# Decoder layer on one core: GpSimd takes the limited decay product in 8 of 32 channel tiles, the shared expert works on full rows, and the order and the banks are laid out anew

## The chip, the cores and the metric

The kernel runs on one core of one Trainium2 chip. The metric is the device time of one execution in microseconds (us), the median of several runs. Five engines run side by side, each with its own instruction stream in order: TensorE (PE, matmul), VectorE (DVE), ScalarE (ACT), GpSimd (POOL) and SyncE (SP, which issues most DMA transfers). They are tied by semaphores that the program waits on by hand.

## The reference

One post-norm decoder layer on 32 sequences of 64 tokens with 128 features, all in float32. Three sublayers follow each other, each with a residual and a layer norm; cut to what matters here:

```python
aiv = x @ W_aiv; a_proj, i_proj, v = split(aiv, 3)        # 1024 channels each
a = sigmoid(a_proj + decay_bias); i = sigmoid(i_proj)
input_signal = sqrt(max(1 - a*a, 1e-8)) * (i * v)
cum_decay = exp(cumsum(log(max(a, 1e-10))))               # over the 64 tokens of a sequence
weighted = input_signal / max(cum_decay, 1e-10)
h = cum_decay * cumsum(weighted)                          # the recurrence
x = layernorm(x + h @ W_mix + b_mix)
p = softmax(where(mask, q k^T / sqrt(8), -1e9)) * mask    # 16 heads of 8, over ctx
x = layernorm(x + ((p @ ctx) @ Wp.T + bp) * mask)
shared = silu(x @ sW1 + sb1) @ sW2 + sb2                  # 64 hidden features
combine = top2(sqrt(softplus(x @ routing_W.T + bias)))    # of 8 experts
routed = sum_e combine_e * (silu(x @ rW1[e] + rb1[e]) @ rW2[e] + rb2[e])
x = layernorm(x + shared + routed)
```

## The kernel before

The 2048 tokens are 16 tiles of 128, in four groups of four tiles (512 tokens, 8 sequences). The 1024 recurrence channels are 8 channel tiles of 128, so there are 32 pairs (g, ct) of group and channel tile; tile number n = 8 g + ct.

For each pair, TensorE projects three times (`project_a`, `project_i`, `project_v`, line 617, one 128x512 matmul each, recorded as two). ScalarE makes the gates: `gate_a` (sigmoid into `a_buf`), `gate_i` (sigmoid into `iv_buf`), `gate_square` (line 1194) and `gate_sqrt` (line 1200, the square root of 1 - a*a into `q_buf`). GpSimd clamps `a` between 1e-10 and 1 (`clamp`, line 361). VectorE then runs six operations:

- `gate_input` (line 1700): i * v, with v read from PSUM;
- `decay` (line 1709): a scan of the running product of `a` into `h_buf`, which begins at 1e10 in each sequence. So min(value, 1) is the factor that the clamp in the reference's division leaves;
- `root_input` (line 1718): the root times i * v, in `q_buf`;
- `limit` (line 1727): min(`h_buf`, 1) * `q_buf`, in one operation, into `q_buf`: the limited decay product of the title;
- `state` (line 1734): the scan of the recurrence, over `h_buf`.

`decay`, `root_input`, `limit` and `state` have both tensor inputs in SBUF. `mix` (line 636) multiplies each `h_buf` tile by W_mix into one bank, 8 matmuls to a group; `mix_copied`, `turn_mix`, `residual1`, the root and `normalise1` make the first norm. `q_buf` has six places (RING), which go round.

Attention works on units of half a tile: `scores` (lines 669 and 675), `score_max` (1745), `shift` (1755), `exps` (1206), `turn_probs` (687), `probs_copied` (1213), `values` (701), `attend` (1768, 1772). Its keys lie spread out in `kexp`, which SyncE fills by 16 small transfers for each pair of tiles (`spread_keys`, line 293). The experts work on chunks of 4, 4, 4, 2 and 2 tiles: `hidden` (754; for the shared expert 759), `silu` (1304), the routing in small operations (on GpSimd for the chunks 0 to 2, on VectorE for 3 and 4), `turn_cf`, `combine_copied` (1244), `spread_cf` (777), `weigh` (1936) and `experts_out` (808; for the shared expert 796), then `residual3`, the last norm and `store` (line 300, on SyncE). `late_normalise` puts the norms of the last two chunks on VectorE.

The shared expert has 64 hidden features, half of the 128 rows. Here `hidden` computes it in two matmuls, one for each half of the chunk's tokens, into the two halves of the rows, so that `silu` works on 128 rows and half of the columns; `experts_out` takes one half in its part 1 and the other behind part 2.

Nothing schedules at run time: the order of the calls in each engine's block is written out call by call, and BANKS is a table of digits that tells which of the eight PSUM banks holds each result. On TensorE each call carries `after=`, the semaphore and the count at which its bank is free. ScalarE's functions are in tables that the program loads by name (`table(...)`), wherever the next call needs another one. `warm_up` transposes the identity four times into a bank that is not read.

Of the kernel before, what the change touches and what calls it, by code (L numbers as in the profile page):

```python
# [20 lines left out]
def decoder_layer(nc, x, ctx_in, mask, w_aiv, decay_bias, w_mix, b_mix, wp, bp, routing_w,  # L21
# [5 lines left out]
    P = 128  # L27
# [22 lines left out]
    RING = 6  # L50
    KT = 2

    with ExitStack() as stack:
# [3 lines left out]
        def sem(name):  # L57
# [104 lines left out]
        sig_made, u_made, h_made = sem("sig_made"), sem("u_made"), sem("h_made")  # L162
        mix_done, mixT_made, mix_turned = sem("mix_done"), sem("mixT_made"), sem("mix_turned")
# [38 lines left out]
            "prep": "0601512727324",  # L202
            "za": "30243263261354275376132072727755",
            "zi": "13106176145354567334477614307366",
            "zv": "25543025615746144141067012542476",
            "mix": "0250",
            "turned": "2532",
            "x1": "7431",
            "scores": "07561050251453024167035331623212",
            "probs": "37572136652633325740417740644317",  # L210
            "values": "7653606417235506",
            "attn": "45531",
            "out": "30055",
            "x2": "25544",
            "logits": "26534",
            "hidden": "6417441577473606720145267",
            "cf": "34257",
            "spread": "67134645376263135347",
            "y": "11101",
# [6 lines left out]
        LATE = (3, 4)  # L226
        e, u, dlt, dg, rc = rt[1], rt[2], rt[4], rt[5], rt[6]
# [17 lines left out]
        def _(sp):  # L245
# [31 lines left out]
            for half in range(2):  # L277
                sp.dma_start(w2_sb[half * HID:(half + 1) * HID, MT, :], s_w2).then_inc(w_in, 16)
# [29 lines left out]
            spread_keys(6)  # L308
            spread_keys(7)
            store(0)  # L310
# [8 lines left out]
        def _(pool):  # L319
# [42 lines left out]

            steps_of = {"bp": 0, "b2": 0}
# [37 lines left out]
            def split_b2(part, behind):  # L401
                pool.wait_ge(w_in, 16 * 7)
# [102 lines left out]
            clamp(0, 3)  # L505
            clamp(0, 4)
            clamp(0, 5)
            clamp(0, 6)
# [1763 lines left out]
```

## Time and profile before

| what | value |
|---|---|
| median of 3 runs (lowest to highest) | 275.03 us (274.82 to 275.30) |
| the profiled execution, its own time | 276.04 us |
| span in its trace | 274.2 us |
| mean granted TensorE clock | 0.971 |
| busy: TensorE, VectorE, ScalarE, GpSimd | 251.1, 240.4, 232.5, 74.9 us |

The span runs from the first instruction to the last; 1.8 us of the execution's own time lie outside it. A TensorE that reads as busy may still wait inside: matmuls overlap, and their ends are modelled. An engine's busy share over the whole span mixes stretches with different limits, so the rows below are by stretch.

### The profile page before, as it was taken

How to read it: one execution, taken by the hardware profiler on the slowest of the kernel's cores; microseconds unless marked ns; L12 is line 12 of the kernel's file. 1: busy time of each engine (PE TensorE's matmuls, PEld its weight loads, DVE VectorE, ACT ScalarE, POOL GpSimd, SP SyncE). 2: the span in 40 equal slices, each digit the busy share in tenths (PEclk: the TensorE clock that was granted, in tenths of full speed). 3: DMA queues.
4: the chain of work that ended last, by engine and by line, in shares of the span. 5: the costliest groups of instructions: out<-in, count | busy, mean ns of one | idle time of the engine just before them, and what ended most of it. 6: DMA issues, size and time to landing. Idle time of an engine off the chain costs nothing.

```text
span 274.2 us, 4990 instructions
## 1 busy us (share of the span) xinstructions
PE 251.1 (92%) x1503; PEld 135.7 (49%) x1503; DVE 240.4 (88%) x535; ACT 232.5 (85%) x397; POOL 74.9 (27%) x139
## 2 busy tenths in 40 slices
PE   4999999997898998999999999899999798998892
PEld 3434453442253464454535673454557263775582
DVE  7399999999999999999999999999997977478553
ACT  4698998989999999999999998889973797775561
POOL 7735036220510333836600224034200034000000
PEclk9999999999999999999999999999999999997568
DMA  5899800000000000000000000000001000101001
GB/s 165 246 282 209 138 4 0 10 13 11 6 2 4 14 13 11 5 11 10 11 11 0 4 0 4 11 8 1 16 8 39 1 2 0 42 0 41 0 1 38
DMA packets 19066, 9.53 MB, mean 35 GB/s; under 512 B 2841, under 2 KB 19040, under 8 KB 19040
## 3 DMA queue, kind: packets, MB, share of 16 engines
q1 hardware_dynamic: 18978, 9.20, 14.6%
q8 instruction: 12, 0.20, 0.3%
q14 instruction: 14, 0.11, 0.2%
q10 hardware_dynamic: 62, 0.02, 0.0%
HBM read 7.11 MB, written 1.05 MB: 30 GB/s over the span
## 4 chain that ended last, share of the span: by engine, by line
PE 49%; ACT 23%; DVE 15%; issue 10%; DMA 1%; DVEq 0%; ACTq 0%
PE bank L617 16%; PE bank L808 6%; PE bank L687 4%; PE bank L701 4%; PE bank L636 4%; DVE h_buf L1709 3%; PE bank L675 3%; PE bank L754 2%; PE bank L796 2%; DVE q_buf L1727 2%; ACT q_buf L1200 2%; ACT probT L1213 2%; DVE smax L1745 2%; DVE h_buf L1734 2%; ACT r L1268 2%
## 5 line engine op out<-in xcount | busy, mean ns | idle before, releaser
L617 PE MATMUL bank<-xT,waiv_sb 128*128 128x512 f32 x192 | 95.4, 616 | 3.5 <-ACT iv_buf L1184 1.8
L361 POOL TENSOR_SCALAR a_buf<-a_buf 128x512 f32<-128x512 f32 x32 | 29.7, 929 | 94.8 <-ACT a_buf L1175 93.5
L617 PEld LDWEIGHTS bank<-xT,waiv_sb 128*128 128x128 f32 x192 | 33.3, 193 | 38.5 <-issue 27.8
L1709 DVE TENSOR_TENSOR_SCAN h_buf<-a_buf,restart 128x520 f32<-128x520 f32 x32 | 40.7, 1273 | 4.1 <-POOL a_buf L361 4.1
L1734 DVE TENSOR_TENSOR_SCAN h_buf<-a_buf,q_buf 128x520 f32<-128x520 f32 x32 | 39.7, 1241 | 0.0
L636 PE MATMUL bank<-h_buf,wmix_sb 128*128 128x512 f32 x64 | 33.2, 611 | 0.9 <-DVE h_buf L1734 0.9
L1745 DVE TENSOR_REDUCE smax<-bank 128x8 f32<-128x512 f32 x32 | 21.7, 681 | 3.4 <-PE bank L675 3.3
L701 PEld LDWEIGHTS bank<-v,probT 128*64 128x64 f32 x512 | 17.3, 137 | 12.7 <-issue 10.1
L1175 ACT ACTIVATE a_buf<-bank,vec 128x512 f32<-128x512 f32 x32 | 21.4, 688 | 2.6 <-PE bank L617 2.3
L1727 DVE SCALAR_TENSOR_TENSOR q_buf<-h_buf,q_buf 128x520 f32<-128x520 f32 x32 | 22.4, 703 | 0.0
L1718 DVE SCALAR_TENSOR_TENSOR q_buf<-q_buf,iv_buf 128x512 f32<-128x512 f32 x32 | 21.9, 688 | 0.4 <-ACT q_buf L1200 0.4
L1700 DVE TENSOR_TENSOR iv_buf<-bank,iv_buf 128x512 f32<-128x512 f32 x32 | 21.5, 678 | 0.8 <-PE bank L617 0.7
L1755 DVE TENSOR_TENSOR prob<-bank,smax 128x512 f32<-128x512 f32 x32 | 21.7, 682 | 0.3
L754 PE MATMUL bank<-attnT,w_sb 128*128 128x512 f32 (+1 forms) x40 | 20.3, 612 | 1.2 <-ACT attnT L1237 0.8
L1184 ACT ACTIVATE iv_buf<-bank 128x512 f32<-128x512 f32 x32 | 18.7, 596 | 2.8 <-PE bank L617 2.8
L687 PE MATMUL bank<-ident,prob 128*128 128x128 f32 x128 | 19.8, 278 | 1.3 <-ACT prob L1206 0.6
L1213 ACT ACTIVATE probT<-bank 128x512 f32<-128x512 f32 x32 | 18.8, 586 | 2.5 <-PE bank L687 2.1
L687 PEld LDWEIGHTS bank<-ident,prob 128*128 128x128 f32 x128 | 14.5, 141 | 12.8 <-issue 7.9
L1194 ACT ACTIVATE q_buf<-a_buf 128x512 f32<-128x512 f32 x32 | 19.7, 624 | 0.8 <-POOL a_buf L361 0.8
L701 PE MATMUL bank<-v,probT 128*64 128x18 f32 x512 | 19.9, 213 | 0.3 <-ACT probT L1213 0.3
L1206 ACT ACTIVATE prob<-prob 128x512 f32<-128x512 f32 x32 | 19.5, 623 | 0.7 <-DVE prob L1755 0.4
L1200 ACT ACTIVATE q_buf<-q_buf 128x512 f32<-128x512 f32 x32 | 19.0, 623 | 0.2
(220 smaller groups left out, 416.6 us busy)
## 6 DMA issues: line engine op xcount, KB each, us to landing
ctx_key<-in_ctx_dram SPq DMA_DIRECT2D x2, 1024.0 KB, 12.4
kexp<-cT SPq DMA_DIRECT2D x128, 8.0 KB
waiv_sb<-in_L_attn_W_aiv_dram SPq DMA_DIRECT2D x3, 384.0 KB, 6.2
x_nat<-in_x_dram SPq DMA_DIRECT2D x4, 256.0 KB, 6.8
ctx_nat<-in_ctx_dram SPq DMA_DIRECT2D x4, 256.0 KB, 3.8
out_dram<-r SPq DMA_DIRECT2D x3, 256.0 KB, 3.2
wmix_sb<-in_L_attn_W_mix_dram SPq DMA_DIRECT2D x1, 512.0 KB, 6.0
w_sb<-in_L_ffn_rW_dram SPq DMA_DIRECT2D x2, 256.0 KB
```

The lines of the kernel that those rows point to most:

```text
L361: nc.gpsimd.tensor_scalar(seqs(a_buf, ct), seqs(a_buf, ct), 1.0, TINY, ALU.min, ALU.max).then_inc(a_clamped, 1)
L617: nc.tensor.matmul(held(what, g * CT + ct)[:, :], waiv_sb[:, part, ct * P:(ct + 1) * P], xT[:, g * TOK:(g + 1) * TOK], start=True, stop=Tr ...
L636: nc.tensor.matmul(held("mix", g)[:, :], wmix_sb[:, ct, :], seqs(h_buf, ct), start=(ct == 0), stop=(ct == CT - 1)).then_inc(mix_done, 1)
L687: last = nc.tensor.transpose(tile(held("probs", U), p), tile(prob[u % PB], p), ident[:, :])
L701: last = nc.tensor.matmul(held("values", T)[b * S:(b + 1) * S, pair * 2 * VC:(pair + 1) * 2 * VC], probT[u % 2][:, p * P + b * S:p * P + ( ...
L754: nc.tensor.matmul(to[:, 0:CHUNKS[c][1] * P], w1_sb[:, m * P:(m + 1) * P], x2T[:, cols(c)], start=True, stop=True).then_inc(hid_ready, 1)
L1200: nc.scalar.activation(seqs(q_buf, n % RING), seqs(q_buf, n % RING), ACT.Sqrt, bias=1.0, scale=-1.0).then_inc(s_made, 1)
L1213: nc.scalar.activation(probT[u % 2][:, :], held("probs", U)[:, :], ACT.Copy).then_inc(prob_copied, 1)
L1709: nc.vector.tensor_tensor_scan(h_buf[:, ct, :], a_buf[:, ct, :], restart[:, :], 0.0, ALU.mult, ALU.add).then_inc(g_made, 1)
L1727: nc.vector.scalar_tensor_tensor(q_buf[:, qn, :], h_buf[:, ct, :], 1.0, q_buf[:, qn, :], ALU.min, ALU.mult).then_inc(u_made, 1)
L1734: nc.vector.tensor_tensor_scan(h_buf[:, ct, :], a_buf[:, ct, :], q_buf[:, n % RING, :], 0.0, ALU.mult, ALU.add).then_inc(h_made, 1)
L1745: nc.vector.tensor_reduce(smax[:, u, :], s3(held("scores", U)[:, :]), AXX, ALU.max).then_inc(max_made, 1)
```

## The change

1. Eight tiles, n = 9, 12, 15, 18, 21, 24, 27 and 30, lose their `limit` on VectorE. GpSimd does the same in two operations (`limit_aside`): the min in place in `h_buf`, and then the product into `q_buf`. `state` waits for `u_aside` in these tiles.
2. The shared expert is computed on 64 rows and all columns: one matmul in `hidden`, one silu of 64 rows, and part 1 of `experts_out` takes all tiles. `s_w2` and `s_b1` are loaded once where they were loaded twice.
3. The calls of all engines are written in another order, with another table of banks; ScalarE has 50 table loads written out where it had 55, and TensorE has three more `warm_up`s. On SyncE the first store goes ahead of the last key transfers.

```diff
         BANKS = {
-            "za": "30243263261354275376132072727755",
+            "za": "23144243623242514350005206515113",
...
+        ASIDE = (9, 12, 15, 18, 21, 24, 27, 30)
+        aside_to = lambda n: sum(k <= n for k in ASIDE)
...
-            for half in range(2):
-                sp.dma_start(w2_sb[half * HID:(half + 1) * HID, MT, :], s_w2).then_inc(w_in, 16)
+            sp.dma_start(w2_sb[0:HID, MT, :], s_w2).then_inc(w_in, 16)
...
             spread_keys(6)
+            store(0)
             spread_keys(7)
-            store(0)
...
+            def limit_aside(g, ct):
+                n = g * CT + ct
+                qn = n % RING
+                pool.wait_ge(g_made, n + 1)
+                pool.nop(nofuse=True)
+                nc.gpsimd.tensor_scalar(h_buf[:, ct, :], h_buf[:, ct, :], 1.0, None, ALU.min).then_inc(g_cut, 1)
+                pool.wait_ge(g_cut, aside_to(n))
+                pool.wait_ge(sig_made, n + 1)
+                nc.gpsimd.tensor_tensor(q_buf[:, qn, :], h_buf[:, ct, :], q_buf[:, qn, :], ALU.mult).then_inc(u_aside, 1)
...
             def hidden(c, m, after=None):
+                width = P if m < MT else HID
...
-                    wide = CHUNKS[c][1] * P // 2
-                    for half in range(2):
-                        last = nc.tensor.matmul(to[half * HID:(half + 1) * HID, 0:wide], w1_sb[:, MT * P:MT * P + HID],
-                                                x2T[:, cols(c)][:, half * wide:(half + 1) * wide], start=True, stop=True,
-                                                skip_group_check=True)
+                nc.tensor.matmul(held("hidden", c * (MT + 1) + m)[0:width, 0:CHUNKS[c][1] * P], w1_sb[:, m * P:m * P + width],
+                                 x2T[:, cols(c)], start=True, stop=True).then_inc(hid_ready, 1)
...
+                    elif part == 1:
+                        lhsT, rhs = tile(hs[0:HID, MT, cols(c)], t), w2_sb[0:HID, MT, :]
...
-                dve.wait_ge(u_made, n + 1)
+                if n in ASIDE:
+                    dve.wait_ge(u_aside, aside_to(n))
+                else:
+                    dve.wait_ge(u_made, n + 1 - aside_to(n))
```

What moved is shown at three places. The first is VectorE at the end of the recurrence, group 3; the line numbers of the two kernels differ by a few. First as it stood (`state(3,5)`, `decay(3,7)`, `root_input(3,7)`, `limit(3,6)`, `weigh(1,1)`, `state(3,6)`, `limit(3,7)`, `state(3,7)`):

```order
L1734 SCALAR_TENSOR_TENSOR h_buf<-a_buf,q_buf 128x520
L1709 SCALAR_TENSOR_TENSOR h_buf<-a_buf,restart 128x520
L1718 SCALAR_TENSOR_TENSOR q_buf<-q_buf,iv_buf 128x8x64
L1727 SCALAR_TENSOR_TENSOR q_buf<-h_buf,q_buf 128x520
L1936 TENSOR_TENSOR ctx_nat<-bank,hs 128x512
L1734 SCALAR_TENSOR_TENSOR h_buf<-a_buf,q_buf 128x520
L1727 SCALAR_TENSOR_TENSOR q_buf<-h_buf,q_buf 128x520
L1734 SCALAR_TENSOR_TENSOR h_buf<-a_buf,q_buf 128x520
```

And now, from `decay(3,6)` to `state(3,7)`:

```order
L1706 SCALAR_TENSOR_TENSOR h_buf<-a_buf,restart 128x520
L1734 SCALAR_TENSOR_TENSOR h_buf<-a_buf,q_buf 128x520
L1706 SCALAR_TENSOR_TENSOR h_buf<-a_buf,restart 128x520
L1936 TENSOR_TENSOR ctx_nat<-bank,hs 128x512
L1724 SCALAR_TENSOR_TENSOR q_buf<-h_buf,q_buf 128x520
L1734 SCALAR_TENSOR_TENSOR h_buf<-a_buf,q_buf 128x520
L1768 RECIPROCAL rden<-bank 128x16
L1772 SCALAR_TENSOR_TENSOR attn<-bank,vec,rden 128x128
L1734 SCALAR_TENSOR_TENSOR h_buf<-a_buf,q_buf 128x520
```

`limit(3,6)` is gone from between `decay(3,6)` and `state(3,6)`; a state scan, a decay scan, a weighing and one product stand there, and an `attend` stands ahead of the last state scan.

The second place is GpSimd in group 3, behind the routing of chunk 0. As it stood, two clamps, the masked values of group 2 in two halves, and so on:

```order
L469 TENSOR_TENSOR cf_rest<-cf,cf_part 128x32
L471 CAST cf_part<-cf_rest 128x4x8x3
L473 TENSOR_TENSOR cf_part<-cf_rest,cf_part 128x4x8x3
L361 TENSOR_SCALAR a_buf<-a_buf 128x8x64 x2
L488 TENSOR_TENSOR v<-ctx_key,mask_key 64x64x8 x2
L361 TENSOR_SCALAR a_buf<-a_buf 128x8x64 x2
L488 TENSOR_TENSOR v<-ctx_key,mask_key 64x64x8 x2
```

And now, from the last step of that routing on:

```order
L486 TENSOR_TENSOR cf_part<-cf_rest,cf_part 128x4x8x3
L363 TENSOR_SCALAR a_buf<-a_buf 128x8x64 x2
L371 TENSOR_SCALAR h_buf<-h_buf 128x520
L374 TENSOR_TENSOR q_buf<-h_buf,q_buf 128x520
L371 TENSOR_SCALAR h_buf<-h_buf 128x520
L374 TENSOR_TENSOR q_buf<-h_buf,q_buf 128x520
L363 TENSOR_SCALAR a_buf<-a_buf 128x8x64 x2
L371 TENSOR_SCALAR h_buf<-h_buf 128x520
L374 TENSOR_TENSOR q_buf<-h_buf,q_buf 128x520
L363 TENSOR_SCALAR a_buf<-a_buf 128x8x64 x2
L501 TENSOR_TENSOR v<-ctx_key,mask_key 64x64x8 x4
```

`limit_aside` for the tiles 21 and 24 stands in a row ahead of `clamp(3,4)`, the one for 27 ahead of the last two clamps, and the masked values of the groups 2 and 3 (four operations) come behind all clamps.

The third place is TensorE near the end, from the last transposes of probabilities to the experts of chunk 3. As it stood:

```order
L687 MATMUL bank<-ident,prob 128x128 x4
L701 MATMUL bank<-v,probT 64x18 x8
L732 MATMUL bank<-ident,r 128x128 x2
L701 MATMUL bank<-v,probT 64x18 x8
L741 MATMUL bank<-rwT,attnT 128x8 x2
L710 MATMUL bank<-ident,attn 128x128 x2
L720 MATMUL bank<-bp_bf,three 128x256
L724 MATMUL bank<-wpT,attnT 128x128 x2
L754 MATMUL bank<-attnT,w_sb 128x256 x3
L732 MATMUL bank<-ident,r 128x128 x2
L754 MATMUL bank<-attnT,w_sb 128x256
```

And now:

```order
L708 MATMUL bank<-ident,prob 128x128 x4
L753 MATMUL bank<-ident,r 128x128 x2
L708 MATMUL bank<-ident,prob 128x128 x4
L762 MATMUL bank<-rwT,attnT 128x8 x2
L722 MATMUL bank<-v,probT 64x18 x16
L731 MATMUL bank<-ident,attn 128x128 x2
L628 MATMUL bank<-ident 128x128 x4
L774 MATMUL bank<-attnT,w_sb 128x256
L741 MATMUL bank<-bp_bf,three 128x256
L745 MATMUL bank<-wpT,attnT 128x128 x2
L628 MATMUL bank<-ident 128x128 x4
L774 MATMUL bank<-attnT,w_sb 128x256 x2
```

The transposes of `ident` alone (line 628) are the second and the third of the new `warm_up`s; the first one stands just ahead of these rows. The first hidden matmul of chunk 3 goes ahead of the output projection of chunk 4.

## Rows read from the trace of the kernel before

**Rows 1.** Busy time by stretch; instructions in brackets, granted clock of TensorE, DMA share, GB/s.

```profile
core 0: us, PE busy (x) PEld busy (x) DVE busy (x) ACT busy (x) POOL busy (x), PEclk, DMA share, GB/s
...
13.70:206.00 192.30, 183.27 (x1041) 91.17 (x1040) 187.97 (x337) 181.81 (x292) 59.59 (x96) 1.00 0.14 29
206.00:248.00 42.00, 37.94 (x353) 24.68 (x351) 30.01 (x111) 30.27 (x65) 4.92 (x18) 1.00 0.05 13
248.00:255.00 7.00, 5.87 (x24) 4.06 (x24) 4.67 (x27) 4.19 (x13) 0.00 (x0) 0.75 0.14 40
255.00:265.00 10.00, 9.57 (x36) 7.68 (x36) 5.50 (x31) 5.21 (x13) 0.00 (x0) 0.50 0.00 0
```

**Rows 2.** Groups of instructions, VectorE: count, busy us, mean ns, idle before and its ender.

```profile
L1709 DVE TENSOR_TENSOR_SCAN h_buf<-a_buf,restart 128x520 f32<-128x520 f32 x32 | 40.7, 1273 | 4.1 <-POOL a_buf L361 4.1
L1734 DVE TENSOR_TENSOR_SCAN h_buf<-a_buf,q_buf 128x520 f32<-128x520 f32 x32 | 39.7, 1241 | 0.0
L1727 DVE SCALAR_TENSOR_TENSOR q_buf<-h_buf,q_buf 128x520 f32<-128x520 f32 x32 | 22.4, 703 | 0.0
L1718 DVE SCALAR_TENSOR_TENSOR q_buf<-q_buf,iv_buf 128x512 f32<-128x512 f32 x32 | 21.9, 688 | 0.4 <-ACT q_buf L1200 0.4
```

**Rows 3.** Timeline, VectorE: start us, duration us, engine, line, operation.

```profile
18.13 0.67 DVE L1727 SCALAR_TENSOR_TENSOR q_buf<-h_buf,q_buf 128x520 f32<-128x520 f32 x1
18.72 0.68 DVE L1718 SCALAR_TENSOR_TENSOR q_buf<-q_buf,iv_buf 128x512 f32<-128x512 f32 x1
...
45.88 1.22 DVE L1734 TENSOR_TENSOR_SCAN h_buf<-a_buf,q_buf 128x520 f32<-128x520 f32 x1
47.02 1.03 DVE L1727 SCALAR_TENSOR_TENSOR q_buf<-h_buf,q_buf 128x520 f32<-128x520 f32 x1
47.98 1.23 DVE L1709 TENSOR_TENSOR_SCAN h_buf<-a_buf,restart 128x520 f32<-128x520 f32 x1
```

**Rows 4.** GpSimd: the clamp's durations (min/median/max), and the group of the masked value copy.

```profile
L361 POOL TENSOR_SCALAR a_buf<-a_buf x32: 612/616/1649, 10.5 to 187.7; 128x512 f32<-128x512 f32 x32
...
L488 POOL TENSOR_TENSOR v<-ctx_key,mask_key 64x512 f32<-64x512 f32 x8 | 8.3, 1038 | 0.9 <-POOL bp_rows L376 0.2
```

**Rows 5.** Timeline, GpSimd, 43 to 47.5 us.

```profile
42.98 4.53 POOL L361 TENSOR_SCALAR a_buf<-a_buf 128x512 f32<-128x512 f32 x3 [6.02 <-ACT a_buf L1175]
```

**Rows 6.** Groups of ScalarE: silu in two shapes, one of the table loads.

```profile
L1304 ACT ACTIVATE hs<-bank,vec 128x512 f32<-128x512 f32 x12 | 7.9, 683 | 1.4 <-PE bank L754 1.3
...
L1304 ACT ACTIVATE hs<-bank,vec 128x256 f32<-128x256 f32 x11 | 4.9, 474 | 0.9 <-PE bank L759 0.8
...
L1310 ACT ACT_TABLE_LOAD x1 | 1.3, 1283 | 0.0
```

**Rows 7.** Timeline, VectorE, end of the recurrence.

```profile
202.23 0.68 DVE L1936 TENSOR_TENSOR ctx_nat<-bank,hs 128x512 f32<-128x512 f32 x1
202.83 1.23 DVE L1734 TENSOR_TENSOR_SCAN h_buf<-a_buf,q_buf 128x520 f32<-128x520 f32 x1
...
204.69 1.24 DVE L1734 TENSOR_TENSOR_SCAN h_buf<-a_buf,q_buf 128x520 f32<-128x520 f32 x1
```

**Rows 8.** Timeline, SP's queue and TensorE: last key transfers, first store, third score tile.

```profile
190.00 11.61 SPq L293 DMA_DIRECT2D kexp<-cT  x16
204.90 0.39 SPq L300 DMA_DIRECT2D out_dram<-r  x1
...
224.28 0.39 PE L669 MATMUL bank<-key_bias,ind 64*128 64x512 bf16 x2
```

**Rows 9.** The chain that ended last, in order of time: start us, us, what.

```profile
257.85 0.72 PE bank L796 x2
...
258.91 0.85 PE bank L808 x4
```

**Rows 10.** Timeline, ScalarE, chunk 3 of the experts.

```profile
251.99 1.28 ACT L1634 ACT_TABLE_LOAD   x1
...
254.99 0.39 ACT L1244 ACTIVATE cfT<-bank 81x256 bf16<-81x256 f32 x1
```

More of the change, by code:

```diff
@@ new lines, in _ @@
+            turn_x1(2, after=(hw_made, 4))
+            project_i(3, 7, after=(attn_made, 8))
+            out_proj(1, after=(attn_made, 7))
+            project_a(3, 7, after=(attnT_made, 2))
+            scores(2, 0, after=(res_made[3], 1), second=(i_made, 32))
+            mix(3, 0, after=(a_made, 32))
+            scores(2, 1, after=(x1T_made, 3), second=(res_made[2], 2))
+            scores(2, 2, after=(i_made, 31), second=(iv_made, 30))
+            mix(3, 1)
+            turn_x2(1, after=(a_made, 31))
@@ new lines, in _ @@
+            mix(3, 2)
+            turn_probs(2, 0, after=(shifted, 20))
+            turn_probs(2, 1, after=(shifted, 17))
+            logits(1, after=(shifted, 19))
+            turn_probs(2, 2, after=(x2T_made, 2))
+            project_v(3, 6, after=(shifted, 18))
+            mix(3, 3)
+            values(2, 0, after=(shifted, 21))
+            values(2, 1)
+            turn_probs(2, 3, after=(prob_copied, 18))
+            scores(2, 3, after=(lg_made, 2), second=(prob_copied, 17))
+            hidden(1, 0, after=(prob_copied, 19))
@@ new lines, in _ @@
+            turn_x2(2, after=(attn_made, 12))
+            turn_probs(3, 0, after=(res_made[2], 3))
+            logits(2, after=(attnT_made, 3))
+            hidden(2, 0, after=(x2T_made, 3))
+            scores(3, 2, after=(shifted, 26), second=(hw_made, 7))
+            hidden(2, 1, after=(shifted, 25))
+            hidden(2, 2, after=(silu_made, 11))
+            turn_probs(3, 1, after=(lg_made, 3))
+            values(3, 0, after=(prob_copied, 25))
+            turn_probs(3, 2, after=(shifted, 28))
@@ L1643, in _ @@
             route_exp(4)
+            normalise3(2)
             route_ln(4)
@@ L2173, in _ @@
+            attend(2, 0)
+            root_input(3, 6)
+            route_inverse(1)
+            score_max(2, 6)
+            shift(2, 6)
+            score_max(2, 7)
+            state(3, 4)
+            gate_input(3, 7)
+            shift(2, 7)
+            decay(3, 5)
+            offset3(0)
+            limit(3, 5)
+            root_input(3, 7)
+            decay(3, 6)
             state(3, 5)
             decay(3, 7)
-            root_input(3, 7)
-            limit(3, 6)
-            weigh(1, 1)
+            weigh(1, 0)
```

1297 lines of the change are left out of this document (617 added, 680 removed).

## The prediction

> **What bounds the kernel now.** I read the busy time by stretch first. Between 13.7 and 206 us, where all four groups run the gated recurrence, VectorE is busy 187.97 of 192.30 us, TensorE 183.27 and ScalarE 181.81 [rows 1]. VectorE has 4.3 us of idle time there, ScalarE 10.5, TensorE 9.0: VectorE is the tightest, the other two follow within 5 us. So time taken off VectorE alone soon meets the others, and time taken off VectorE and ScalarE together still meets TensorE. After 206 us no engine is full: TensorE 37.94 of 42.00 us, then a short chain from engine to engine. From 255 to 265 us TensorE is busy 9.57 of 10.00 us at a granted clock of 0.50, which is 1.2 GHz; up to 248 us it was granted 1.00 (2.4 GHz), and in between 0.75 [rows 1].
>
> I then read VectorE's groups: two scans and two products per tile of the recurrence, 32 of each [rows 2]. Last I read how VectorE and GpSimd run beside each other, which decides this change.
>
> **The products moved away.** Eight `limit` products leave VectorE. A product is recorded with 0.67 us, but the next one starts 0.59 us behind it [rows 3], so VectorE gets back 8 x 0.60 = 4.8 us.
>
> GpSimd gets 16 operations. The `min` is a tensor_scalar on 520 columns; its nearest row is the clamp on 512, 0.61 us alone and up to 1.65 us [rows 4]. The product is a two-input operation; its nearest row is the masked value copy of 512 columns, 1.04 us [rows 4]. GpSimd needs 0.61 + 0.1 + 1.04 = 1.75 us for one of the eight, 14 us in all, and was busy 59.6 of 192.3 us in that stretch [rows 1], so it has the room.
>
> The price is paid on VectorE. Three clamps in a row took 4.53 us instead of 1.9 [rows 5]: they stood behind scans. And in the same stretch a product that takes 0.68 took 1.03 us, right behind a scan of 1.22 [rows 3]: a clamp had waited for that scan to end and went first, and the product stood for 0.35 us. So the two engines hold each other up when VectorE runs an operation with both inputs in SBUF. Over the whole run this is small so far: the decay scans average 1273 ns against 1.23 us undisturbed, 32 x 0.043 = 1.4 us; the state scans 1241, 0.4 us; the products 703 and 688 against some 0.68 and 0.67, 1.3 us in all [rows 2, 3]. That is 3.1 us for 32 clamps, 0.1 us each.
>
> For the 16 new operations the bounds are: below, nothing, if each finds VectorE reading PSUM; above, 8 x (0.35 + 0.78) = 9.0 us, where 0.78 is 1.04 less the 0.26 us that also separate the clamp's 0.61 from the 0.35. I take 0.1 us for a `min`, as for a clamp, and 0.3 for a product: it is longer, and the order rows show recurrence work close around it more often than not. Together 8 x 0.4 = 3.2 us. **VectorE keeps 4.8 - 3.2 = 1.6 us.**
>
> The Trainium skill (SBUF — State Buffer, "Who interferes with whom") speaks against this change: it says that a VectorE instruction with two SBUF inputs and a GpSimd instruction that reads SBUF exclude each other for the whole instruction, whichever comes second. The trace agrees on who meets whom, but the loser stood for 0.35 us behind a clamp of 0.61 [rows 3, 4]. By the page with the loser always VectorE the change would cost 8 x (0.61 + 1.04) = 13.2 us against 4.8, an estimate that the sum above does not use.
>
> The new wait: `state` now waits for GpSimd in eight tiles. The tightest is the last (tile 30): between its `decay` and its `state` VectorE has a state scan, a decay scan, a weighing and a product, 1.15 + 1.15 + 0.6 + 0.6 = 3.5 us by the spacings of [rows 3, 7], while GpSimd needs 1.75 us plus up to one scan of waiting at each of its two operations, 4.0 us. At worst `state(3,6)` comes 0.5 us late, and the last mix behind it. Behind the waiting GpSimd stand clamps; the two helpers in a row at tiles 21 and 24 hold `clamp(3,4)` for 3.5 us, whose reader on ScalarE comes some 20 instructions later, so that is hidden; uncovered it would cost the same 3.5 us once.
>
> **Five table loads fewer.** Before the fourth mix copy ScalarE has five ACT_TABLE_LOADs less, 5 x 1.28 = 6.4 us [rows 6]. Two shared silus there go from 128x256 to 64x512, 474 to 683 ns [rows 6], +0.4. ScalarE is not what ends the stretch, so I do not count the 6.0 us. What it can remove is VectorE's idle time, part of which is ScalarE's lateness: at most 4.3 us, at least nothing, or a loss of as much if the new order fits worse than the old. I take 1.0 us, nearer to nothing, since TensorE's work is the same and is within 5 us of VectorE's.
>
> **The end.** Three edits. First, `route_softplus(3)` goes ahead of `residual2(4)` on VectorE and `normalise3(2)` moves behind the last silus of chunk 3. Before, the silu table load began at 251.99 us and the copy of the combine weights ended at 255.38 [rows 10]. The table load still stands behind the root of chunk 4, so only the combine copy, now two silus earlier, gains: 0.5 us. Second, the shared expert on full rows: in chunk 3 two pieces of 0.72 us become one piece of four matmul records, 0.85 us by its neighbour [rows 9], -0.6 us; in chunk 4 somewhat less; a silu and a hidden matmul get about 0.1 to 0.2 us longer in each. Net -0.5 us. Third, three dummy transposes (`warm_up`) stand on TensorE between the value matmuls and the expert ones; four transposes take about 0.5 us, and they lie where TensorE waits for copies, so I count nothing; without that cover they cost 1.5 us. The end gives **1.0 us**, with bounds of -2.5 and +1.5.
>
> **Moved at no cost.** `store(0)` now stands ahead of the last key spread on SP's queue. It was issued at 204.90 us, and the 16 key transfers take 11.61 us to issue [rows 8]. The keys are then all issued at 216.9 and landed perhaps two us later; `scores(3,2)` began at 224.28 [rows 8] and is now two or three places earlier on TensorE, about 222. The cover is 3 us; each us that `normalise3(0)` slips beyond that stops TensorE for a us. One fewer load of `s_w2` and of `s_b1`, the constants ahead of the first scan, key masks earlier, and the banks: no reader waits for these now, nothing.
>
> **The sum.** 276.0 (the profiled execution) - 1.6 - 1.0 - 1.0 = 272.4; it lies 1.0 us above the median of the three runs, 275.03, so against the median 275.0 - 3.6 = 271.4 us, rounded to **271.5**. Its own range, with the bounds of the idle time and of the contention half used, is 269.5 to 273.8.
>
> **The rivals.**
> 1. *The port eats the gain* (slower). If the 16 operations meet two-SBUF work nearly each time, VectorE loses up to 9.0 us for the 4.8 saved. It decides where one helper costs VectorE more than 0.6 us, and it shows in the dense recurrence of group 3. With 7 us of contention, VectorE is 2.2 us worse; with the tightest `state` 0.5 us late and little gained at the end it gives 275.0 + 2.2 + 0.5 - 0.5 = 277, range 275.6 to 279. For it: VectorE is 98% full there and two thirds of its work are two-SBUF operations [rows 1, 2]. Against it: clamps cost 0.1 us each, although they arise at the same places. This is the page's rule at work, as far as the traces bear it out. Chance 0.20.
> 2. *TensorE takes over* (nothing changes). TensorE's work in the middle stays 183.3 us; a new order whose waits for banks fall differently can eat the 2.6 us: 274.6, range 273.8 to 275.6. Against it: TensorE has 9.0 us idle there. Chance 0.15.
> 3. *The clock holds* (much faster). If the dummy transposes keep TensorE at 2.4 GHz, 255 to 265 us halves for what is TensorE's own work: 9.57 us to 4.8 [rows 1]; as VectorE and ScalarE have 5.5 and 5.2 us there in the same chain, I take 3.8 us: 267.5, range 265 to 269.5. Against it: TensorE was busy 37.94 of 42.00 us before the clock fell, and 1.5 us of extra work in that is little. Chance 0.18.
>
> **How the numbers follow.** The forecast has 0.47. A measurement of this kernel can tell about 0.2% from no change, 0.55 us; of rival 2 a third lies below 274.5. Faster: 0.47 + 0.18 + 0.05 = 0.70; within 0.2%: 0.10; slower: 0.20. The range takes in the forecast, all of rival 2, the upper part of rival 3 and the lower part of rival 1: 267 to 276.5, with about 0.08 left out below and 0.11 above.
>
> **What would show it.** Right: VectorE's recurrence ends about 2.5 us before the 205.93 us of the last state scan [rows 7]; scans and remaining products average some 0.02 to 0.05 us longer than now; the GpSimd product takes 1.04 to 1.4 us; 51 table loads against 56 in all. Wrong: decay scans averaging over 1.33 us (rival 1); VectorE waiting for GpSimd by more than 2 us in sum before `state`; a granted clock of 1.00 after 250 us (rival 3); TensorE waiting for keys after 215 us; recurrence ending where it did (rival 2).

## The result, and the profile after

The changed kernel took 278.35 us (median of 4 runs, 277.66 to 278.47) against 274.92 us for the kernel before on the same chip: a ratio of 1.0113, 95% interval 1.0066 to 1.0159. It is some 3 us slower, where 3.5 us faster were forecast, and it lies above the range. The profiled execution took 278.29 us, 2.25 us more than the one of before (276.04). Executions of one kernel differ with TensorE's clock: of 143 executions of the kernel before that ran beside the experiments, 31 had a mean granted clock of 0.987 or more and took 272.2 to 273.1 us, and the others, at 0.981 or less, took 274.0 to 277.4 us.

The windows of the changed kernel, same stretches and columns as [rows 1]:

```profile
core 0: us, PE busy (x) PEld busy (x) DVE busy (x) ACT busy (x) POOL busy (x), PEclk, DMA share, GB/s
13.70:206.00 192.30, 181.71 (x1007) 88.83 (x1007) 182.23 (x319) 173.62 (x283) 87.48 (x112) 0.98 0.15 27
206.00:248.00 42.00, 39.45 (x347) 26.75 (x345) 32.23 (x105) 29.84 (x63) 5.01 (x19) 1.00 0.07 17
248.00:255.00 7.00, 6.25 (x55) 5.59 (x55) 4.68 (x30) 1.38 (x7) 0.00 (x0) 0.58 0.01 2
255.00:265.00 10.00, 7.85 (x38) 5.31 (x37) 6.11 (x36) 8.99 (x20) 0.00 (x0) 0.84 0.09 26
```

VectorE, TensorE and ScalarE were all less busy than before up to 206 us, and yet the last state scan ended at 209.48 us where it had ended at 205.93. So these engines stood still more. From there to the end it took 67.0 us against 68.3: the end gained, the recurrence lost. One number is new in kind: the granted clock, 1.00 in [rows 1], is 0.98 in the long stretch.

```profile
208.25 1.23 DVE L1734 TENSOR_TENSOR_SCAN h_buf<-a_buf,q_buf 128x520 f32<-128x520 f32 x1
```

The changed kernel's groups on VectorE, for [rows 2], with mean time and idle time ahead:

```profile
L1734 DVE TENSOR_TENSOR_SCAN h_buf<-a_buf,q_buf 128x520 f32<-128x520 f32 x32 | 41.2, 1286 | 3.2 <-POOL q_buf L374 3.2
L1706 DVE TENSOR_TENSOR_SCAN h_buf<-a_buf,restart 128x520 f32<-128x520 f32 x32 | 40.5, 1265 | 3.1 <-POOL a_buf L363 3.1
L1724 DVE SCALAR_TENSOR_TENSOR q_buf<-h_buf,q_buf 128x520 f32<-128x520 f32 x24 | 18.4, 766 | 0.1
```

State scans waited 3.2 us for GpSimd's product, in two places (longest 2.1 us, ahead of `state(1,7)`; 1.1 ahead of `state(2,5)`). In [rows 2] they waited for nothing. The two new operations on GpSimd, each with its shortest, median and longest duration in ns:

```profile
L371 POOL TENSOR_SCALAR h_buf<-h_buf x8: 1497/1506/2317, 55.5 to 202.4; 128x520 f32<-128x520 f32 x8
```

```profile
L374 POOL TENSOR_TENSOR q_buf<-h_buf,q_buf x8: 1283/1294/2157, 57.1 to 204.8; 128x520 f32<-128x520 f32 x8
```

The `min` never took less than 1.50 us, where 0.61 was taken from the clamp of [rows 4], and the product 1.28 where 1.04 was taken. With 0.1 between them the pair needs 2.9 us undisturbed, not 1.75. The longer ones stood beside scans, as the clamps of [rows 5] did. GpSimd's timeline around `limit_aside(2,5)`, and VectorE's beside it:

```profile
147.94 2.32 POOL L371 TENSOR_SCALAR h_buf<-h_buf 128x520 f32<-128x520 f32 x1
150.34 1.80 POOL L374 TENSOR_TENSOR q_buf<-h_buf,q_buf 128x520 f32<-128x520 f32 x1
```

```profile
147.40 1.54 DVE L1706 TENSOR_TENSOR_SCAN h_buf<-a_buf,restart 128x520 f32<-128x520 f32 x1
148.87 1.04 DVE L1724 SCALAR_TENSOR_TENSOR q_buf<-h_buf,q_buf 128x520 f32<-128x520 f32 x1
149.83 1.23 DVE L1706 TENSOR_TENSOR_SCAN h_buf<-a_buf,restart 128x520 f32<-128x520 f32 x1
152.17 1.65 DVE L1734 TENSOR_TENSOR_SCAN h_buf<-a_buf,q_buf 128x520 f32<-128x520 f32 x1 [1.11 <-POOL q_buf L374]
```

Both sides stretch: the min to 2.32 us, the product on VectorE to 1.04, and the state scan comes 1.11 us late and then takes 1.65.

### The profile page after: what moved, and what is told of

The parts are those of the page before. It is cut to its first block, busy times and chain, and to the rows that moved or that the text cites. A ratio compares the mean times of both kernels' runs of the same rounds, so it can differ in the third digit from the quotient of the medians.

```text
span 276.5 us, 5003 instructions
## 1 busy us (share of the span) xinstructions
PE 251.7 (91%) x1505; PEld 136.6 (49%) x1505; DVE 239.4 (87%) x527; ACT 226.5 (82%) x392; POOL 103.9 (38%) x155
## 4 chain that ended last, share of the span: by engine, by line
PE 46%; ACT 16%; DVE 15%; POOL 11%; issue 10%; DVEq 0%; POOLq 0%; ACTq 0%
PE bank L638 11%; PE bank L811 7%; PE bank L657 6%; PE bank L774 5%; PE bank L722 4%; PE bank L708 4%; PE bank L696 4%; DVE h_buf L1734 3%; POOL a_buf L363 2%; ACT r L1270 2%; DVE q_buf L1715 2%; DVE iv_buf L1697 1%; POOL h_buf L371 1%; ACT a_buf L1177 1%; DVE st L1781 1%
## 5 line engine op out<-in xcount | busy, mean ns | idle before, releaser
L363 POOL TENSOR_SCALAR a_buf<-a_buf 128x512 f32<-128x512 f32 x32 | 29.1, 910 | 76.0 <-ACT a_buf L1177 74.6
L638 PEld LDWEIGHTS bank<-xT,waiv_sb 128*128 128x128 f32 x192 | 33.9, 192 | 38.8 <-issue 31.9
L1734 DVE TENSOR_TENSOR_SCAN h_buf<-a_buf,q_buf 128x520 f32<-128x520 f32 x32 | 41.2, 1286 | 3.2 <-POOL q_buf L374 3.2
L1706 DVE TENSOR_TENSOR_SCAN h_buf<-a_buf,restart 128x520 f32<-128x520 f32 x32 | 40.5, 1265 | 3.1 <-POOL a_buf L363 3.1
L657 PE MATMUL bank<-h_buf,wmix_sb 128*128 128x512 f32 x64 | 34.5, 624 | 2.1 <-DVE h_buf L1734 2.1
L774 PE MATMUL bank<-attnT,w_sb 128*128 128x512 f32 (+3 forms) x50 | 23.9, 577 | 0.0
L708 PE MATMUL bank<-ident,prob 128*128 128x128 f32 x128 | 19.2, 279 | 0.6 <-ACT prob L1208 0.6
L811 PE MATMUL bank<-w_sb,ctx_nat 128*128 128x128 f32 x128 | 17.5, 286 | 1.4 <-DVE ctx_nat L1936 1.4
```

The costliest lines, as they stand in the source:

```text
L363: nc.gpsimd.tensor_scalar(seqs(a_buf, ct), seqs(a_buf, ct), 1.0, TINY, ALU.min, ALU.max).then_inc(a_clamped, 1)
L638: nc.tensor.matmul(held(what, g * CT + ct)[:, :], waiv_sb[:, part, ct * P:(ct + 1) * P], xT[:, g * TOK:(g + 1) * TOK], start=True, stop=Tr ...
L657: nc.tensor.matmul(held("mix", g)[:, :], wmix_sb[:, ct, :], seqs(h_buf, ct), start=(ct == 0), stop=(ct == CT - 1)).then_inc(mix_done, 1)
L708: last = nc.tensor.transpose(tile(held("probs", U), p), tile(prob[u % PB], p), ident[:, :])
L774: nc.tensor.matmul(held("hidden", c * (MT + 1) + m)[0:width, 0:CHUNKS[c][1] * P], w1_sb[:, m * P:m * P + width], x2T[:, cols(c)], start=Tr ...
L811: last = nc.tensor.matmul(tile(held("y", c), t), lhsT, rhs, start=(part == 0 and t == 0), stop=(part == MT + 1), skip_group_check=True)
```

## Experiments on the pairs

All ratios are to the kernel before, run on the same chip, with their 95% intervals; between experiments the chip changed, and the kernel before took 274.9 to 275.2 us on each. The theories at the outset: GpSimd's pair is too slow and VectorE waits (A), the new order itself loses (B), and VectorE's scans get longer beside GpSimd's operations (C; the prediction calls this the port).

**Order alone.** `ASIDE = ()`, the eight `limit` calls back in VectorE's order, the helpers gone from GpSimd's:

```diff
-        ASIDE = (9, 12, 15, 18, 21, 24, 27, 30)
+        ASIDE = ()
-            limit_aside(1, 1)
...
             root_input(1, 1)
             residual1(0)
+            limit(1, 1)
```

> The changed kernel with all 32 limited decay products back on VectorE; the new order, the new banks, the shared expert on full rows and the three extra dummy transposes stay. Theory A (GpSimd is late): the pair on GpSimd takes 1.50 + 1.28 us at the least where 1.75 was forecast, and VectorE's scans wait 6.3 us for GpSimd in the changed kernel; without the pairs those waits go and the eight products cost 4.8 us, some of which the shorter scans give back: 275 to 277.5 us, and the last state scan ends about 2 us earlier than the 209.5 of the changed kernel. Theory B (the new order itself loses, through TensorE's idle time between 60 and 95 and between 135 and 155 us): 280 us or more, since the products come on top. Theory C (the port: scans beside GpSimd get longer): decay scans go from 1265 to about 1235 ns, state scans from 1286 to about 1235, and the time as in A.

Measured: 276.07 us, ratio 1.0059 (1.0015 to 1.0103); the last state scan ended at 207.2 us. By the middle of the ratios, A and C hold for about half of the loss (1.0113 to 1.0059) and B for the other half, though the two intervals overlap. The 280 us that were expected under B did not come, but the order alone, with less work on ScalarE, is slower than before. (Of the 6.3 us of waits in the expectation, 3.2 were for products; the rest, 3.1 ahead of decay scans, were for clamps, and [rows 2] has 4.1 of those.) Its groups on VectorE give the contention without the forecast's guesses:

```profile
L1726 DVE TENSOR_TENSOR_SCAN h_buf<-a_buf,q_buf 128x520 f32<-128x520 f32 x32 | 40.0, 1250 | 0.0
L1698 DVE TENSOR_TENSOR_SCAN h_buf<-a_buf,restart 128x520 f32<-128x520 f32 x32 | 39.4, 1232 | 3.8 <-POOL a_buf L363 3.8
L1716 DVE SCALAR_TENSOR_TENSOR q_buf<-h_buf,q_buf 128x520 f32<-128x520 f32 x32 | 22.7, 713 | 0.1
```

With the pairs, a state scan is 36 ns longer, a decay scan 33, a remaining product 53, and the small `drop` products of the norms went from 2.3 to 3.7 us in sum: 32 x 0.036 + 32 x 0.033 + 24 x 0.053 + 1.4 = 4.9 us. That is 0.61 us for each pair, against the 0.60 that VectorE gets back for each product: the gain is eaten. That state scans then also waited 3.2 us comes on top.

**The form of the min.** One edit to the changed kernel, and then four forms side by side:

```diff
-                nc.gpsimd.tensor_scalar(h_buf[:, ct, :], h_buf[:, ct, :], 1.0, None, ALU.min).then_inc(g_cut, 1)
+                nc.gpsimd.tensor_scalar(h_buf[:, ct, :], h_buf[:, ct, :], 1.0, 0.0, ALU.min, ALU.max).then_inc(g_cut, 1)
```

> The changed kernel with one edit: the min on GpSimd is written with two operations, min 1 and then max 0, as the clamp has two (the values are never negative, so the result is the same). Theory A (GpSimd is late, and the form with one operation is the slow one): the min falls from 1.50 to about 0.62 us, the pair from 2.8 to about 1.9 us alone, VectorE's waits for GpSimd fall by half, and the time comes to 275 to 277 us. If the form does not matter (the clamp is quick because of its view of 8 x 64): the min stays at 1.5 us and the time at 278. Theory B (the order loses): the min may fall, the time stays at 278.

> A look at the duration of the min alone: the eight go through four forms, two of each: flat 520 columns with one operation, flat with min and max, the view of 8 x 64 with one operation, the same view with min and max. If the second operation decides, the shortest of each form are 1.50, 0.62, 1.48 and 0.62 us; if the view decides, 1.50, 1.50, 0.62 and 0.62; if both are needed, only the last is short. The time says little, since the forms are mixed; between 275 and 278.5 us.

Measured: the two-operation form took 0.62 us at its shortest. With the forms mixed, the view of 8 x 64 took 0.62 with two operations (first line, from GpSimd's timeline at 90 us) and the flat tile 1.51 with one (second, at 110 us); a flat tile with two took 0.62 as well:

```profile
90.41 0.62 POOL L374 TENSOR_SCALAR h_buf<-h_buf 128x512 f32<-128x512 f32 x1
...
110.48 1.51 POOL L376 TENSOR_SCALAR h_buf<-h_buf 128x520 f32<-128x520 f32 x1 [0.18 <-POOL b_rows L394]
```

On the flat tile the second operation decides, and with two operations the shape does not matter. (The view with one operation took 2.4 and 2.5 us; as the two-operation min also stretched up to 1.42 us in this run, its own time was not seen.) Why one operation is the slower form stays open. The kernel with the two-operation min took 276.57 us, ratio 1.0068 (1.0031 to 1.0104); the one with four forms 276.99 in its one run. With the quick min in all eight, state scans waited 1.3 us instead of 3.2. So the slow min was worth some 1.2 us by the ratios, 1.8 by the medians, with intervals that overlap; without it the time was still not below the order alone. The contention did not shrink with the min: against the order alone it comes to 5.2 us (decay scans 1303 ns, state scans 1270, `root_input` 711, products 756, `drop` 3.0 us in sum).

**Nobody makes the eight products**, in the changed kernel and in the kernel before: the most that moving them could give.

```diff
                 if n in ASIDE:
-                    dve.wait_ge(u_aside, aside_to(n))
+                    dve.wait_ge(sig_made, n + 1)
+                    dve.wait_ge(g_made, n + 1)
```

> The changed kernel with the eight limited products made by nobody: GpSimd's pairs are gone and VectorE does not take them back, so the state scans of these tiles read the root times i * v without the factor. It is the most that the change could have brought if the pairs had cost nothing. Theory A' (VectorE's time counts in full, and only GpSimd's lateness and the port ate it): 4.8 us below the order alone (276.1), some 271.3 us. Theory B' (the order is bound by TensorE and its waits, and VectorE's time is worth little): 274 to 276 us, with VectorE's idle time up by nearly the 4.8 us.

> The kernel before with the limited products of the same eight tiles made by nobody; nothing else is changed. Theory A': some 4.8 us below the kernel before, 270.3 us. Theory B': TensorE's 183 of 192 us take over after one or two us, 272.5 to 274.5 us.

Measured: in the new order 274.11 us, ratio 0.9963 (0.9924 to 1.0003), so 2.0 to 2.6 us below the order alone; in the order of before 274.88 us, ratio 1.0001 (0.9969 to 1.0033): no change, where both expectations had a gain. In the order of before the 4.8 us of VectorE's time were worth at most 0.9 us by this interval. They were not quite worth nothing: the last state scan ended at 204.76 us, 1.2 us earlier, and among executions with the same mean granted clock (0.971, 0.977, 0.980) the medians are 0.5 to 0.8 us below those of the kernel before. But none of the 12 executions had a clock of 0.987 or more, as 31 of 143 of the kernel before had, so the ratio hides part of the gain. Up to 206 us VectorE's busy time fell from 187.97 [rows 1] to 184.65 us, TensorE's stayed at 183.43 beside 183.27:

```profile
13.70:206.00 192.30, 183.43 (x1043) 91.61 (x1042) 184.65 (x332) 181.83 (x292) 59.83 (x96) 1.00 0.15 30
```

**Pairs where there is room**, in the order of before:

> The kernel before in its own order, with eight products moved to GpSimd in the form with two operations for the min (0.62 us), in eight other tiles, those with the most time between their inputs and their state scan (tiles 8, 9, 11, 16, 20, 24, 25, 26; 7.6 to 23 us in the trace of before). No state scan should wait for GpSimd. What remains is the port: VectorE gets back 4.8 us and pays about 3.4 us in longer scans, as the records of the changed kernel against those of the order alone say. If the port is all, 0 to 1.5 us faster than before: 273.5 to 275.2 us. If the lateness of GpSimd is what costs, without it the whole 4.8 us would show: 270.5 to 272 us. If VectorE's time is worth little, no change: 275 us.

Measured: 277.02 us, ratio 1.0082 (1.0039 to 1.0124), slower than any of the three expectations allowed. No state scan waited for GpSimd, and it lost all the same, by VectorE's longer operations. Against [rows 2], the decay scans went from 1273 to 1403 ns, `root_input` from 688 to 757, the state scans from 1241 to 1281; 32 x (0.130 + 0.069 + 0.040) = 7.6 us, nearly 1 us for each pair, where 3.4 us in all had been expected:

```profile
L1731 DVE TENSOR_TENSOR_SCAN h_buf<-a_buf,restart 128x520 f32<-128x520 f32 x32 | 44.8, 1403 | 4.1 <-POOL a_buf L364 4.1
L1759 DVE TENSOR_TENSOR_SCAN h_buf<-a_buf,q_buf 128x520 f32<-128x520 f32 x32 | 41.0, 1281 | 0.0
L1740 DVE SCALAR_TENSOR_TENSOR q_buf<-q_buf,iv_buf 128x512 f32<-128x512 f32 x32 | 24.1, 757 | 0.2 <-ACT q_buf L1222 0.2
```

Less the 4.8 us given back, 2.8 us remain, and about as much shows: the last state scan ended 2.7 us later than before, at 208.59 us, and executions with a clock of 0.979 to 0.981 took 277.4 to 277.9 us where those of the kernel before at 0.980 and 0.981 took 274.1 to 275.1. So in this order time added to VectorE, counted net, cost nearly all of itself, while time taken off it brought a quarter at most. Why the contention is larger here than in the new order stays open.

**Five pairs**, the tight ones (tiles 15, 21, 30) back on VectorE, min in two operations:

> The changed kernel with the min in two operations and only five pairs: the products of tiles 15, 21 and 30, whose state scans waited for GpSimd or had the least room, are back on VectorE. If the waits before these scans are what is left of the cost of the pairs, they go (1.3 us at tile 15) and the time falls from 276.6 to 275 to 276 us, level with the order alone or below it. If the port or the order is what is left, it stays at 276 to 277 us.

Measured: 275.32 us, ratio 1.0027 (0.9994 to 1.0061). The waits for GpSimd ahead of state scans are gone, and the time is level with the order alone or a little below, as expected. The intervals do not tell it from the order alone, nor from the kernel with eight pairs and the quick min.

## Experiments on the order

In the profile of the changed kernel TensorE stands still for 2.03 us ahead of `turn_x1(0)` and for 1.79 us ahead of `values(0,2)`; behind each of them the granted clock falls to 0.50, which is 1.2 GHz. The two waits, the one ahead of `turn_x1(0)` in the kernel before, and the changed kernel's windows of 2 us:

```profile
63.31 1.39 PE L671 MATMUL bank<-ident,r 128*128 128x128 f32 x4 [2.03 <-ACT r L1270]
...
94.00 1.11 PE L722 MATMUL bank<-v,probT 128*64 128x18 f32 x32 [1.79 <-ACT probT L1215]
```

```profile
66.39 0.66 PE L650 MATMUL bank<-ident,r 128*128 128x128 f32 x4 [1.65 <-ACT iv_buf L1184]
```

```profile
64.00:66.00 2.00, 1.94 (x4) 0.49 (x4) 2.00 (x4) 2.00 (x5) 0.00 (x0) 0.72 0.04 8
66.00:68.00 2.00, 2.00 (x11) 0.40 (x10) 1.17 (x2) 0.91 (x2) 0.85 (x2) 0.50 0.06 12
68.00:70.00 2.00, 2.00 (x8) 0.68 (x4) 1.43 (x2) 0.41 (x1) 1.92 (x2) 0.93 0.04 8
...
92.00:94.00 2.00, 0.21 (x2) 0.03 (x1) 0.01 (x1) 1.99 (x4) 1.92 (x2) 1.00 0.06 12
94.00:96.00 2.00, 1.66 (x33) 1.42 (x34) 1.85 (x2) 2.00 (x5) 0.12 (x1) 0.90 0.08 16
96.00:98.00 2.00, 2.00 (x3) 0.68 (x2) 2.00 (x3) 0.95 (x2) 0.00 (x0) 0.50 0.07 16
98.00:100.00 2.00, 2.00 (x11) 1.30 (x10) 1.61 (x4) 1.97 (x3) 0.00 (x0) 0.75 0.06 12
```

TensorE (first column after the length) is full in the slow stretches while VectorE and ScalarE run dry. What the clock takes is an estimate, the length of each window times what its clock lacks of 1.00: 2 x (0.28 + 0.50 + 0.07) = 1.7 us at the first place and 2 x (0.10 + 0.50 + 0.25) = 1.7 at the second. All nine profiles of the new order without dummies (those above and the next three) have such a stretch before 206 us, the changed kernel two; of the four in the order of before none has one, although TensorE waits 1.65 us ahead of `turn_x1(0)` in the kernel before too.

**Waits filled with moved work.** Four calls were moved, in the kernel with five pairs and in the order alone; then only the two shown:

```diff
+            project_a(2, 0, after=(i_made, 13))
             turn_x1(0, after=(i_made, 14))
-            project_a(2, 0, after=(i_made, 13))
...
+            turn_probs(0, 3, after=(prob_copied, 1))
             scores(0, 3, after=(shifted, 6), second=(prob_copied, 2))
             mix(1, 6)
-            turn_probs(0, 3, after=(prob_copied, 1))
```

> The kernel with five pairs (275.32 us) and four calls moved, so that TensorE has work where it stood still: one projection ahead of turn_x1(0), turn_probs(0,3) and its copy earlier, one projection ahead of prep(3), and route_softplus(0) ahead of split_b2(4) on GpSimd. In its profile TensorE waits 1.69, 2.04, 1.87 and 1.81 us at these places, and behind the third the granted clock stands at 0.50 for 3.5 us. Theory T (the recurrence ends when TensorE has done its some 183 us of work and its waits, and a wait of some 2 us can also bring a stretch at 0.50 that costs 1.7 us more): the waits shrink by 3 to 5 us in sum, no stretch at 0.50 before 206 us, and the time falls by 2.5 to 5 us, to 270.5 to 273 us, below the kernel before. Theory V (VectorE's work and its waits bound it): it changes by less than 1 us.

> The same four moves in the order without any pair (276.07 us). Theory T: it falls by the same 2.5 to 5 us, to 271 to 273.5 us, and the pairs are worth little either way once the waits are filled: within 1 us of the kernel with five pairs. Theory V: 275 to 276 us, some 2.4 us behind the five pairs, since three of its eight fifths of the VectorE time are missing.

> The kernel with five pairs and only the first two of the four moves (the projection ahead of turn_x1(0), and turn_probs(0,3) with its copy), those whose waits stand right ahead of a stretch at 0.50 in the changed kernel. Theory T: the two waits shrink from 3.9 to 1 us or less and the stretch behind them goes (1.7 us): 2.5 to 4 us less than 275.3 us, 271.3 to 273 us, unless the time saved is waited for again at 143 us. Theory V: less than 1 us.

Measured: 275.96 (ratio 1.0041, 1.0008 to 1.0075), 275.31 (1.0024, 0.9991 to 1.0058) and 276.47 us (1.0058, 1.0020 to 1.0095). None fell by the 2.5 us or more of theory T, which fails as it was put. With five pairs and all four moves TensorE's longest waits were 1.5, 1.3 and 1.2 us in place of 2.0, 1.9 and 1.7, but there were more of them, 9.3 us of idle time from 13.7 us to the last state scan instead of 10.1: work drawn forward left most of the waiting for later. The clock fell all the same, at 67 us, behind two waits of 1.2 and 0.9 us.

**Waits filled with dummies.** Nothing is moved; six dummy transposes are added where TensorE stands still, in banks that are free there:

```diff
+            warm_up(4, 4, after=(i_made, 13))
+            warm_up(5, 4, after=(i_made, 13))
+            warm_up(6, 4, after=(i_made, 13))
             turn_x1(0, after=(i_made, 14))
...
+            warm_up(8, 5, after=(prob_copied, 3))
+            warm_up(9, 5, after=(prob_copied, 3))
+            warm_up(10, 5, after=(prob_copied, 3))
             values(0, 2, after=(prob_copied, 4))
```

> The changed kernel with six dummy transposes of the identity (four pieces each) on TensorE, three ahead of turn_x1(0) and three ahead of values(0,2), in banks that are free there: its profile shows TensorE waiting 2.03 and 1.79 us at these two places, and behind each the granted clock at 0.50 for 3.4 us. No call is moved. Theory K (the stretches at 0.50 follow from TensorE standing still, and cost some 1.7 us each): no stretch at 0.50 between 60 and 110 us, and 1.5 to 3.4 us less than the changed kernel: 275 to 277 us. If the clock falls for another reason, or what it costs is not on the path: the time stays at 278.3 us, or grows by up to 0.6 us where the dummies run over the wait.

> The same six dummy transposes in the new order without any pair (276.07 us; one stretch at 0.50 before 206 us, from 94.5 to 98.0 us). Theory K: that stretch goes, and with it about 1.7 us: 274 to 275 us, level with the kernel before, so that the clock is what the new order itself loses. Otherwise 276 us.

> The same six dummy transposes in the kernel with five pairs and the min in two operations (275.32 us; one stretch at 0.50 before 206 us, from 92.9 to 96.4 us). Theory K: 273 to 274.3 us, below the kernel before (275.0). Otherwise 275.3 us.

Measured: in the changed kernel 276.62 us, 1.7 less by the medians; the ratio, 1.0103 (1.0065 to 1.0141) against 1.0113, leaves that open. In the order alone 273.35 us, ratio 0.9959 (0.9920 to 0.9999), from 276.07. With five pairs 272.81 us, ratio 0.9950 (0.9909 to 0.9991), from 275.32: faster than both kernels. Both gained more than expected. In all three profiles the clock stays at 1.00 up to 206 us. Three windows in the order alone, without dummies and then with them:

```profile
92.00:94.00 2.00, 0.68 (x24) 0.71 (x25) 2.00 (x2) 1.99 (x5) 0.00 (x0) 1.00 0.05 9
94.00:96.00 2.00, 2.00 (x17) 0.99 (x15) 2.00 (x4) 1.73 (x4) 0.00 (x0) 0.64 0.08 16
96.00:98.00 2.00, 2.00 (x5) 0.78 (x4) 0.56 (x1) 1.65 (x2) 0.00 (x0) 0.51 0.06 12
```

```profile
92.00:94.00 2.00, 1.53 (x31) 1.32 (x30) 2.00 (x3) 1.99 (x5) 0.00 (x0) 1.00 0.05 9
94.00:96.00 2.00, 2.00 (x21) 1.12 (x18) 2.00 (x4) 2.00 (x5) 0.00 (x0) 1.00 0.10 22
96.00:98.00 2.00, 2.00 (x12) 1.07 (x9) 2.00 (x5) 1.97 (x3) 0.00 (x0) 1.00 0.07 15
```

Theory K holds: the order itself lost by the clock. All executions together say the same: of 89 in the new order without dummies 4 had a mean granted clock of 0.986 or more, of the 46 with the six dummies (one more experiment below included) 21. One stretch accounts for 1.7 of the 2.5 to 2.7 us gained. The rest isn't settled; it may go with the clock after 206 us, which differs between executions.

**Two controls.** Dummies in the kernel before, three ahead of its `turn_x1(0)`; and in the best kernel `route_softplus(0)` ahead of `split_b2(4)` on GpSimd:

> The kernel before with three dummy transposes ahead of turn_x1(0), where its TensorE waits 1.65 us. Its own profile shows no stretch at 0.50 before 206 us. Theory K (the dummies help only where the clock falls): nothing gained, 274.5 to 275.5 us; so what e12 and e13 gained was a loss of the new order, given back. If dummies help by themselves, some 1 to 2.5 us faster, 272.5 to 274 us.

> The kernel with five pairs and six dummies (272.81 us), and route_softplus(0) ahead of split_b2(4) on GpSimd: in the profile ScalarE waits 2.3 us for that routing at 140 us, TensorE 1.81 us behind it, and VectorE 1.7 and 0.8 us behind that. If these waits are on the path: 1 to 1.8 us less, 271 to 271.8 us. If other engines' work fills the gain, as it did when waits were filled with moved work: 272.5 to 273 us.

Measured: 274.96 us, the median of the kernel before in the same runs (ratio 0.9980, 0.9942 to 1.0019): no gain is seen where the clock does not fall. The other took 272.80 us, ratio 0.9934 (0.9898 to 0.9970), level with the kernel that it was made from. ScalarE's wait of 2.3 us and TensorE's of 1.8 went from its profile, and no gain of its own is shown.

**The shared expert on full rows**, alone in the kernel before (`hidden`, `silu` and `experts_out` as in the change):

> The kernel before with one part of the change alone: the shared expert on 64 rows and all columns (hidden, silu and experts_out as in the changed kernel; the loads are left doubled). The forecast gave it -0.5 us at the end: 274.5 us. If the silu of 64 rows, which is longer (683 against 474 ns), or the later part 1 is what counts at the end: 275 to 276 us. Either way within 1 us of the kernel before.

Measured: 274.60 us, ratio 1.0014 (0.9975 to 1.0052). Half a microsecond can't be told from nothing here.

## Why the prediction was wrong

The sum had -1.6 us for the pairs and -2.0 us for the order and the end. By the ratios they came to +1.5 and +1.6 us. The step that failed for the pairs is the price of one `limit` on GpSimd, in its own time and in what it costs VectorE; for the order, the idle time, in which no term stood for the clock ahead of 206 us.

- **The bound.** "VectorE is the tightest, the other two follow within 5 us" is right for TensorE by [rows 1] (4.7 us less busy) and not for ScalarE (6.2 us less). It is true of busy time, but it is no price: without the eight products the kernel before took the same time, or some 0.6 us less at the same clock. Rival 2 had an engine that takes over, and gave VectorE's time too much even so; that the engine is TensorE fits its unchanged 183.4 us, but isn't shown. Net time added to VectorE, on the other hand, did count nearly in full (2.7 of 2.8 us in the kernel with room).
- **"GpSimd needs 0.61 + 0.1 + 1.04 = 1.75 us".** Failed: 2.9 us at the least, 3.4 by the means (1.70 + 0.1 + 1.56). The `min` was priced from the clamp because it is a tensor_scalar of nearly the same size [rows 4]. The clamp carries two operations, the `min` one, and a row of before with one operation was passed over: its GpSimd line 386, 598 ns for 128 columns of bf16, nearly what the clamp takes for 512. It is of another type and has a factor for each row, so it would have been a warning, not a price:

```profile
L386 POOL TENSOR_SCALAR b_part<-b_part,part_of x6: 598/598/1312, 94.0 to 117.1; 81x128 bf16<-81x128 bf16 x6
```

  For the product, 1.28 us was measured against 1.04. The Trainium skill (GPSIMD Engine Reference, "3.1 Elementwise — side-by-side cycle accounting") gives about 2.6 cycles per element for a tensor_tensor; at the 1.2 GHz of that section this is an estimate of 1.13 us for 520 columns, to which it adds the dispatch. The measured 1.28 us lies nearer to that than to the 1.04 us of the masked copy.
- **The new wait.** `state(3,6)`, called the tightest, did not wait. `state(1,7)` and `state(2,5)` did, 3.2 us in sum against the 0.5 us that were the worst case; with the min at 0.62 us 1.3 of them were left. The clamp behind the two helpers in a row held nobody up, as forecast.
- **"Together 8 x 0.4 = 3.2 us" of contention.** Too low: 4.9 us, within the bounds of 0 to 9.0. VectorE kept nothing of its 4.8 us. That is rival 1, just at the point where it was to decide (0.6 us per helper). The measured 278.35 us also lies in rival 1's range of 275.6 to 279, but by luck: half of the loss came from the order, and the sign "decay scans averaging over 1.33 us" did not show (1265 ns). How much the price depends on the place, the kernel with room showed: 7.6 us there.
- **"I take 1.0 us" for the table loads.** ScalarE's busy time fell by 6.0 us as worked out, 51 loads against 56, and no gain in the recurrence shows. Instead the order cost 0.6%: in its profile one stretch at 1.2 GHz behind a TensorE wait, two in the changed kernel. The prediction allowed a loss "if the new order fits worse than the old", but no term and no rival stood for the clock in the recurrence; it was looked for at the end only (rival 3). Freed from those stretches by dummies, the order alone is 0.4% faster than before, 1.1 us (0 to 2.2), of the 2.0 us that the terms for idle time and for the end had promised.
- **"The end gives 1.0 us".** Right in size: from the last state scan on, 67.0 us against 68.3. Over the profiles of all experiments it is 66.6 us on average in the thirteen of the new order and 67.6 in the four with the end of before. Which of the three edits did it wasn't settled. The granted clock from 255 to 265 us was 0.84 in place of 0.50, but that need not be the change's doing: in the three other profiles with the end of before it was 0.83, 0.84 and 0.99. So the 0.50 on which rival 3 put 3.8 us was that of one execution, and not of the kernel.

By the ratios, in us of 275: order alone +1.6, the eight products gone -2.6, pairs with the quick min in their place +2.9, the slow min +1.2; in sum 3.1. Each ratio is known to about 1 us either way.

## What to carry to other kernels

Price an operation from a row with the same number of operations and inputs on the same engine, not only of the same name and size. Before moving work off the busiest engine, leave that work out altogether and time it: what comes of that is the most that the move can bring. Here it was a quarter of the time removed at most in the order of before, and about half in the new one. What the move puts back on that engine can still cost in full. And when a new order is slower with less work, read the granted clock in short windows behind each of TensorE's waits, and fill the waits with dummies, as a test, ahead of reordering anything.

## What was not expected of the hardware

- On GpSimd a tensor_scalar with min and max on 520 float32 columns took 0.62 us, with min alone 1.50 us.
- Pairs on GpSimd of 2.9 us undisturbed, and of 1.9 us just as much, lengthened VectorE's operations by some 0.6 us each in one order. In another, pairs of 1.9 us lengthened them by 1 us each, without any wait between the two engines.
- Some TensorE waits of 1.8 to 2.0 us were followed by stretches at 1.2 GHz that cost an estimated 1.7 us each, and so were two waits of 1.2 and 0.9 us. The wait of 1.65 us in the kernel before was not, and a wait of 2.04 us ahead of `turn_x1(0)` in the order alone was not either. With six dummy transposes in the waits the clock stayed at 2.4 GHz up to 206 us in all four profiles.
